# Cross-attention and FP4 feed-forward: two early tiles of row maxima, one ahead of the products with the values and one behind the sums

**Profiler page.** The page is one execution under the profiler, slowest core; times in us unless marked ns, Lnnn a source line. Parts: engine busy times, 40 slices in busy tenths (PEclk is TensorE's granted clock), DMA queues, the critical chain, the costliest instruction groups (busy, mean ns, idle before and its releaser), DMA issues. The chain is left out here.

```text
span 1245.0 us, 20679 instructions
## 1 busy us (share of the span) xinstructions
PE 1093.6 (88%) x7004; PEld 877.0 (70%) x7004; DVE 935.4 (75%) x1380; ACT 485.4 (39%) x900; POOL 471.7 (38%) x296
## 2 busy tenths in 40 slices
PE   1977989989889899799889889857899999999997
PEld 1976766767667677577567667535788888888885
DVE  8965788798896897986887986857966665666643
ACT  1441533534534443443344444345433333333321
POOL 7010533543534533543444444432333332232321
PEclk9998989999989999999899899778999999999998
DMA  6466335346254263253343451552111111111100
GB/s 218 137 193 148 92 98 159 90 119 166 52 154 119 52 171 101 75 152 98 97 139 97 111 139 44 168 181 102 34 51 57 63 42 42 42 42 59 46 23 25
DMA packets 84315, 124.45 MB, mean 100 GB/s; under 512 B 12336, under 2 KB 44080, under 8 KB 84272
## 3 DMA queue, kind: packets, MB, share of 16 engines
q1 hardware_dynamic: 84272, 123.88, 34.2%
HBM read 59.74 MB, written 27.00 MB: 70 GB/s over the span
## 5 line engine op out<-in xcount | busy, mean ns | idle before, releaser
L776 ACT ACTIVATE probs<-score_bank 125x448 f32<-125x448 f32 x384 | 202.2, 542 | 284.3 <-PE score_bank L971 280.1
L711 POOL TENSOR_TENSOR half_sum<-probs 125x672 f32<-125x672 f32 x128 | 218.3, 1711 | 176.8 <-ACT probs L776 176.5
L822 DVE TENSOR_REDUCE mx<-max_banks 112x1 f32<-112x752 f32 x256 | 233.0, 934 | 57.8 <-PE max_banks L950 57.0
L950 PE MATMUL max_banks<-kstack,qstack 96*112 96x376 f32 x512 | 151.5, 379 | 40.3 <-DVE mx L822 36.5
L971 PE MATMUL score_bank<-qstack,kstack 128*125 128x224 f32 x768 | 154.0, 289 | 6.7 <-DMA qstack<-mrow 3.5
L971 PEld LDWEIGHTS score_bank<-qstack,kstack 128*125 128x125 f32 x768 | 133.2, 192 | 29.8 <-ACT probs L776 12.1
L950 PEld LDWEIGHTS max_banks<-kstack,qstack 96*112 96x112 f32 x512 | 79.1, 185 | 98.2 <-DVE mx L822 59.2
L75 PE MATMUL gu_banks<-w_hi,yT_hi 128*128 128x512 f32 (+1 forms) x336 | 126.0, 375 | 3.6 <-DVE raw_buf L1416 3.6
L77 PE MATMUL gu_banks<-w_hi,yT_lo 128*128 128x512 f32 (+1 forms) x336 | 124.7, 371 | 0.0
L1085 PE MATMUL side_bank<-probs,v_sb 125*32 125x224 f32 x1536 | 111.0, 400 | 3.5 <-ACT v_sb L791 3.5
L75 PE MATMUL side_bank<-ctx_hi,early_w 128*128 128x376 f32 (+1 forms) x256 | 91.3, 357 | 11.9 <-POOL ctx_lo L704 8.8
(11 more groups left out here) (127 smaller groups left out, 2331.5 us busy)
## 6 DMA issues: line engine op xcount, KB each, us to landing
kstack<-kT_hi SPq DMA_DIRECT2D x256, 93.8 KB, 2.2
raw_buf<-ctxT SPq DMA_DIRECT2D x8, 1500.0 KB, 7.0
kstack<-kT_lo SPq DMA_DIRECT2D x128, 93.8 KB, 2.2
qstack<-q_s SPq DMA_DIRECT2D x96, 112.0 KB, 2.3
w_s<-w_T SPq DMA_DIRECT2D x33, 256.0 KB, 2.1
wt<-w_items SPq DMA_DIRECT2D x8, 1024.0 KB, 6.2
early_w<-w_s SPq DMA_DIRECT2D x4, 1024.0 KB, 6.8
late_lo<-w_s SPq DMA_DIRECT2D x5, 768.0 KB, 6.7
```

What stands on the lines that cost most here:

```text
L711: nc.gpsimd.tensor_tensor(half_sum[:, h, :], probs[:, h, 0:3 * SQ], probs[:, h, 3 * SQ:6 * SQ], ALU.add).then_inc(sums_ready, 1)
L776: nc.scalar.activation(probs[:, h, 2 * cp * SQ:2 * (cp + 1) * SQ], score_banks[(HALF * h + cp) % 2][0:CH, 0:2 * SQ], ACT.Exp, scale=SCORE_ ...
L822: nc.vector.reduce_max(mx[:, 2 * h + t:2 * h + t + 1], max_banks[0:QT, t, :, 0:KH], AX.XY).then_inc(max_ready, 1)
L950: last = nc.tensor.matmul(max_banks[0:QT, t, s, 0:KH], qstack[0:96, g, h, t * QT:(t + 1) * QT], kstack[0:96, g, h, k0:k0 + KH], start=True ...
```

**Starting point.**

| what | value |
|---|---|
| time, median of 3 | 1253.43 us (1242.94 to 1258.09) |
| the profiled execution: span | 1245.0 us (its own time is not given; the three timed ones are those above) |
| mean granted TensorE clock | 0.956 |
| PE busy | 1093.6 us, 88% |
| DVE (VectorE) busy | 935.4 us, 75% |
| ACT busy | 485.4 us, 39% |
| POOL (GpSimd) busy | 471.7 us, 38% |
| from 120 to 820 us, inside the attention: PE, DVE busy | 628.8 us, 576.8 us of 700 |

**Task.**

```python
qh, kh, vh = (proj(q, wq, bq), proj(k, wk, bk), proj(v, wv, bv))
scores = jnp.einsum('bhqd,bhkd->bhqk', qh, kh) / jnp.sqrt(jnp.float32(D_K))
probs = jax.nn.softmax(scores, axis=-1)
ctx = jnp.einsum('bhqk,bhkd->bhqd', probs, vh)
concat = ctx.transpose(0, 2, 1, 3).reshape(B, S, D_MODEL)
return concat @ wo.T + bo
```

**Change tried.** Two tiles of a unit are early in place of three (`EARLY`). On TensorE the first stands ahead of all products with the values, the second behind the sums; before, the three stood between the chunks of those products, ahead of chunks 1, 3 and 5. The third tile becomes one of the main part's, which has six in place of five; its first is tile 2 and its last stands one score pair into the run of head 2's and head 3's scores later than before, right ahead of the first scores of head 3. VectorE's order follows from the same constant: it reads tile 0 between the two parts of `add_chunks`, and tile 1 alone behind the second.

```diff
-EARLY = 3
-EARLY_AT = (1, 3, 5)
+EARLY = 2
@@ attend, TensorE, behind the loop over the plan
+                    def early(n):
+                        if has_early(g, last):
+                            nb, ng = divmod(g + 2, G)
+                            early_max_scores(b * G + (g + 2), ng, k_count(b + nb, ng),
+                                             (b + nb) * (16 * Q_DMAS) + 16 * Q_DMAS, n)
+
                     bank = products_bank(g, last)
+                    early(0)
                     wait(pe, *left[bank])
...
                         elif c == NCH - 2:
                             pe.wait_ge(probs_ready, b * (G * PAIRS) + (PAIRS * g + PAIRS))
-                        if has_early(g, last) and c in EARLY_AT:
-                            nb, ng = divmod(g + 2, G)
-                            early_max_scores(b * G + (g + 2), ng, k_count(b + nb, ng),
-                                             (b + nb) * (16 * Q_DMAS) + 16 * Q_DMAS,
-                                             EARLY_AT.index(c))
                         for h in range(HG):
                             nc.tensor.matmul(side_banks[bank][h * DK:(h + 1) * DK, 0:SQ],
...
                     last_mm.then_inc(pv_done, 1)
+                    early(1)
```

**Forecast.** TensorE and VectorE were taken to bound each other by turns, the sums waiting for VectorE or, in unit 0, GpSimd. +7 and +10 us, less some 4 us for units bound by TensorE alone, gave 1266 us, between 1243 and 1288.

**After the run.** Change in run time: +2.7%.

The changed kernel took 1285.8 us, median of 4 (1283.5 to 1289.3), against 1252.9 us before: a ratio of 1.0268, 95% interval 1.0225 to 1.0311. That is 34 us slower by the ratio. The profiled execution took 1289.3 us, with a span of 1287.5 us and a mean granted TensorE clock of 0.927 (0.956 before).

A forecast was written before the change was run, and what follows sets the result against it.

The forecast's parts named there:

- The bound ahead of the sums: At a unit's end the sums wait for VectorE's last addition (unit 0: GpSimd), so they start about 0.25 us earlier.
- hardly any of it is on the path: In the products with the values, some 2 us of TensorE's time per unit seemed at stake, hardly any deciding the time.
- VectorE's wait for tile 1: Behind its last addition VectorE idles about 1 us, because its next tile is made only behind the sums.
- Units 1 to 3: VectorE's added idle time and moved reduction, against a little TensorE slack: 0.3 us each on balance, 24 units, +7 us.
- The end of unit 0: Splitting the context starts about 2 us later and the next unit waits: 1 to 2 us in seven batches, +10 us.
- The shrinking: At unit 0's end, the later context split (4.47 us) overlaps GpSimd's share less and gets shorter; no separate size given.
- The count of early tiles: One VectorE reduction of 0.93 us moves into the main part, where VectorE is nearly full; part of units 1 to 3's cost.

**Why the prediction was wrong.**

**The bound ahead of the sums: right.** It said that the sums wait for VectorE's last addition (in unit 0 for GpSimd), so that breaks taken out of the products with the values bring them forward by 0.25 us and no more. Before, they began 0.26 us behind the addition; after the change, 0.15 us (555.49 against 555.34).

**The step that failed: "hardly any of it is on the path".** It took TensorE's freed time as time that costs nothing when it is idle, and gave it no term in the sum. Before the change that time lay about in pieces of 1.4 us and less between tiles and chunks. After it, it is one wait of 1.9 to 2.6 us in most of units 1 to 3, and behind it TensorE's granted clock falls to 0.50, its 1.2 GHz level, for 3 to 7 us of dense products. Of the 21 waits of more than 1.6 us in the changed kernel's trace, 19 were followed by 7 us at a mean clock below 0.9. The same holds of only 2 of the 32 ends of units with the two early tiles left between the chunks (waits up to 1.5 us), and of 4 of the 32 in the kernel before.

That the wait and its clock cost time is shown by filling it: with six stray rounds of a tile's products in it, which bring nothing forward, the kernel took 1256.5 us in place of 1285.8, 28 us less by the ratios. This is the main cause. It is not the whole of the rise, though, since the stray products took away more of the low clock than the change had added. Between the first and the last load of the rows of maxima the kernel spent 69 us at 0.50 before the change, 123 us after it, and 28 us with the stray products, while that part took 690.7, 728.7 and 697.9 us. The 54 us that the change added cost at most half of their length, 27 us. At the rate of the stray products (30.8 us less time for 95 us less at 0.50) an estimate is 18 of the 38 us.

The Trainium skill, "TensorE: Matmul & The Clock Gate", section "Why this matters for your kernels", advises against long idle gaps between bursts of matmuls, as they bring the clock back to its lower level. The trace agrees that idle time does this, but here waits of 1.9 to 2.6 us, shorter than the gaps named there, were enough, and the measurement decides.

**VectorE's wait for tile 1: right in kind, too small.** The prediction said that VectorE would idle about 1 us behind its last addition, because its next tile is made only behind the sums. It idled 2.06 us at the end of a unit 1 at the low clock, and 1.30 us with the stray products. With tile 1 made ahead of the sums, and nothing else changed, the kernel took 1270.9 us in place of 1285.8. The part between the loads became 14.3 us shorter, and the time at 0.50 there only some 7 us, worth 3 us at most, so some 11 us of the rise or more come from tile 1's place: the second cause. How much of it is VectorE's wait, and how much the half microsecond by which TensorE's wait became shorter as well (2.08 us for 2.61), was not separated.

**Units 1 to 3, forecast +0.3 us each, +7 us in all: too small.** Take the stretch from one load of the rows of maxima to the next, which holds the end of one unit and the main part of the next one, as a median over seven batches. Behind the ends of units 1, 2 and 3 it grew by 3.1, 3.5 and 1.2 us. With the stray products it was still 1.8, 0.8 and 1.4 us above that before: some 4 us a batch in place of 0.9 us, in units that hardly ran at the low clock.

**The end of unit 0, forecast +10 us in all: no such cost is seen.** The prediction had VectorE's splitting of the context start 2 us later and the next unit wait for it. It did begin later, 2.8 us behind the start of the sums in place of 0.5 us:

```profile
532.82 1.34 PE L1097 MATMUL side_bank<-half_sum,ones 125*32 125x224 f32 x24 [0.38 <-POOL half_sum L710]
...
534.73 0.94 DVE L821 TENSOR_REDUCE mx<-max_banks 112x1 f32<-112x752 f32 x1 [3.83 <-PE max_banks L949]
535.59 2.34 DVE L812 TENSOR_TENSOR ctx_lo<-raw_buf,ctx_hi 128x750 fp32r<-128x750 f32 x2
```

(the timeline of the changed kernel). But it took 2.34 us in place of 4.47 us, since GpSimd's own share was done at 536.28, and it ended 5.1 us behind the start of the sums, against 5.0 us before. The stretch with unit 0's end and the main part of unit 1 became shorter, 22.9 us for 23.3 (21.4 us with the stray products). The shrinking was named in the prediction and not carried through. The Trainium skill, "GPSIMD Engine Reference", section "Key points", states that GpSimd shares its SBUF interfaces with VectorE and contends with VectorE's instructions of two SBUF inputs; the trace agrees: the same two subtractions, of two SBUF inputs each, took 4.47 us beside GpSimd's and 2.34 us mostly alone.

**The count of early tiles.** The prediction charged the reduction moved into the main part as part of its cost. With two early tiles at the old places, between the chunks, and only the count changed, the kernel took 1246.3 us, 0.26% less than before (interval 0.02% to 0.50% less). That run also has the later last tile of the main part, which stands two score pairs later than before, not one: it is ahead of the first pair of head 3's scores, and was ahead of the second pair of head 2's. So neither explains the rise. A small cost may be hidden, since the run spent 41 us at 0.50 between the loads, and the kernel before 69 us.

**The sum and the range.** 1266 us was 20 us short and its range ended at 1288 us, so the time lay inside it; but a rise of 13 us was forecast and one of 33 us measured. The term that was left out, the clock behind the collected wait, is worth some 18 us by the estimate above, and the other terms together the rest, 11 to 20 us. That their forecast sum of 13 us lies in that span is luck: the ends of units 1 to 3 cost more than was forecast, and the end of unit 0 gained where it was to cost 10 us.

**What to carry to other kernels.**

Before taking breaks out of TensorE's work in front of a wait that something else ends, add up what they sum to in one piece: work that only reaches the wait sooner turns many short waits into one long one, and the clock behind it can cost as much again as the wait (in one unit here some 3 us, half of 6.1 us at 0.50, behind a wait of 2.6 us). Here it was better to leave work that is not urgent between (1246.3 us), and stray products in the wait (1256.5 us) were cheaper than the idle time (1285.8 us). And look at the granted clock in a window right behind each longest wait, not at its mean over the page; and before a gain is put down to the clock, compare the time at the lower clock in the kernel before, in the changed one and in the cured one.

**What the runs showed of the hardware that was not expected.**

Idle time of TensorE of 1.9 to 2.6 us, behind 2.5 us of narrow products (125x32 weights), was followed by a fall of the granted clock to 0.50 in 19 of 21 cases, mostly for 3 to 7 us. In one of them it was 0.50 although PE was busy all of those 6.10 us. With waits of 0.96 to 1.43 us in the same place, and the products spread by tiles between them, the mean clock of the 7 us behind stayed at 1.00 in 18 of 19 cases. At 0.50 the products of 376 columns took 0.52 to 0.54 us where they took 0.33 to 0.34 us at 1.00. Twelve products of 96x376 that nobody reads, put into the wait, kept the mean clock of the 7 us behind above 0.9 in 21 of 22 cases.
